# Low half of a transposed activation moved from VectorE to POOL, and three engines' orders laid out anew, in a pipelined attention and FFN kernel

## The edit

The low half of the landed x (`x_low_landed`) goes from VectorE to POOL, one half behind each of the two inverse roots of the second norm, which are issued one by one for this. On VectorE the first `hidden` comes ahead of the FFN addition, whose second half goes behind the first moments; the second half of the second norm goes behind `hidden(f, 3)`, and the block transpose of it ahead of `hidden(f, 4)`. On ScalarE the second half of u's high part goes behind `hid_high(g, 5)`, the first gate goes between the two squares, and `hid_high(f, 3)` ahead of the fifth gate. TensorE waits for the copies of w3 at the first down projection and no longer at the end of its first step.

```diff
--- before.py
+++ after.py
@@ -429,6 +429,9 @@
                     pe.wait_ge(hid_lo_last, n - (NU - 2) + 1)
                 else:
                     pe.wait_ge(hid_lo_ready, b * NU + n + 1)
+                if isinstance(b, int) and b == 0 and n == 0:
+
+                    pe.wait_ge(w3_copied, 3)
                 if n == HC:
 
                     pe.wait_ge(hid_hi_ready, b * (NU + 1) + NU + 1)
@@ -534,8 +537,6 @@
                 up(0, 4)
                 up(0, 5)
 
-                pe.wait_ge(w3_copied, 3)
-
             def step(a):
 
                 f, g = a - 1, a - 2
@@ -718,13 +719,14 @@
             def step(a, ahead):
                 f, g = a - 1, a - 2
                 z_high(a)
-                u_high(a)
+                u_high(a, (0,))
                 hid_high(g, 5)
+                u_high(a, (1,))
                 tail_stack(g)
                 x2_high_landed(f)
                 squares(a, 0)
+                gates(f, 0)
                 squares(a, 1)
-                gates(f, 0)
                 gates(f, 1)
                 hid_high(f, 0)
                 hid_high(f, 1)
@@ -735,8 +737,8 @@
                     x_high_landed(a + 1, 1)
                 gates(f, 3)
                 hid_high(f, 2)
+                hid_high(f, 3)
                 gates(f, 4)
-                hid_high(f, 3)
                 gates(f, 5)
                 hid_high(f, 4)
 
@@ -807,12 +809,6 @@
 
                     dve.wait_ge(x2T_landed, (b - 1) * 64)
                 turn_blocks(turned2, xn2).then_inc(turned2_ready, 1)
-
-            def x_low_landed(b, k):
-
-                dve.wait_ge(x_hi_ready, (b - 2) * KD + k + 1)
-                dve.tensor_tensor(in_order(xT_lo, k), landed_as(xT_raw, k), in_order(xT_hi, k).bitcast(F32),
-                                  ALU.subtract).then_inc(x_lo_ready, 1)
 
             def x2nd_low():
 
@@ -998,27 +994,23 @@
                 mask(a, 1)
                 if ahead:
                     turn1(a + 1)
+                hidden(f, 0)
                 add_ffn(g, (0,))
-                hidden(f, 0)
-                add_ffn(g, (1,))
                 hidden(f, 1)
                 add_half(a, 0)
                 half_stats(a, 0)
                 add_half(a, 1)
                 half_moments(a, 0)
+                add_ffn(g, (1,))
                 half_stats(a, 1)
-                if ahead:
-                    x_low_landed(a + 1, 0)
                 half_moments(a, 1)
                 hidden(f, 2)
                 norm2(a, 0)
+                hidden(f, 3)
                 norm2(a, 1)
                 if ahead:
-                    x_low_landed(a + 1, 1)
-                hidden(f, 3)
+                    turn2(a)
                 hidden(f, 4)
-                if ahead:
-                    turn2(a)
                 hidden(f, 5)
 
             first_step()
@@ -1055,8 +1047,8 @@
 
                 inv_std(b + 1, mv1, mv1_ready, (b + 1) * NB, veps1, veps1_ready, rstd1, rstd1_ready)
 
-            def inv_std2(b):
-                for h in range(2):
+            def inv_std2(b, halves=range(2)):
+                for h in halves:
                     inv_std(b * 2 + h, mv2, mv2_ready, b * NB + 2 * h + 2, veps2, veps2_ready, rstd2, rstd2_ready,
                             slice(2 * h, 2 * h + 2), up=FFN_UP)
 
@@ -1121,6 +1113,12 @@
                     lo, hi = COPIES12[n]
                     pool.tensor_copy(flat16[:, lo * P:hi * P], flat[:, lo * P:hi * P].bitcast(F32)).then_inc(w12_copied, 1)
 
+            def x_low_landed(b, k):
+
+                pool.wait_ge(x_hi_ready, (b - 2) * KD + k + 1)
+                pool.tensor_tensor(in_order(xT_lo, k), landed_as(xT_raw, k), in_order(xT_hi, k).bitcast(F32),
+                                   ALU.subtract).then_inc(x_lo_ready, 1)
+
             def first_step():
                 hid_low(0, 0)
                 at_low(1)
@@ -1148,7 +1146,12 @@
                 at_low(a)
                 hid_low(f, 0)
                 hid_low(f, 1)
-                inv_std2(a)
+                inv_std2(a, (0,))
+                if ahead:
+                    x_low_landed(a + 1, 0)
+                inv_std2(a, (1,))
+                if ahead:
+                    x_low_landed(a + 1, 1)
                 hid_low(f, 2)
                 hid_low(f, 3)
                 hid_low(f, 4)
```

## The program it belongs to

```python
def _layernorm(x, axis=-1, eps=1e-05):
    m = jnp.mean(x, axis=axis, keepdims=True)
    v = jnp.var(x, axis=axis, keepdims=True)
    return (x - m) / jnp.sqrt(v + eps)

def attn(x, w_attn, w_o):              # x 8x512x256, windows of W = 128 rows
    qkv = x @ w_attn.T
    q, k, v = jnp.split(qkv, 3, axis=-1)
    q = q / W
...
    sim = jnp.einsum('bwie,bwje->bwij', bq, bk2)   # own window and the one before
    sim = jnp.where(keep[None], sim, 0.0)
    attn = jnp.square(jax.nn.relu(sim))
    out = jnp.einsum('bwij,bwje->bwie', attn, bv2)
    return out.reshape(Bn, Tn, Dn) @ w_o.T

def ffn(x, w1, w2, w3):                # h = 704
    x1 = _bitlinear(x, w1)             # x @ _quantize(w).T
    x2 = _bitlinear(x, w2)
    hidden = jax.nn.sigmoid(x1) * x2
    return _bitlinear(hidden, w3)

x = x + attn(_layernorm(x), w_attn, w_o)
x = x + ffn(_layernorm(x), w1, w2, w3)
```

## The kernel as it stood

| | |
|---|---|
| median of 3 runs | 239.06 us (239.0 to 240.82) |
| profiled execution | 238.87 us, span 237.1 us |
| TensorE busy | 228.8 us (96%) |
| VectorE busy | 190.3 us (80%) |
| ScalarE busy | 126.8 us (53%) |
| POOL busy | 121.1 us (51%) |
| granted TensorE clock | full, 1.0 in every slice |

### One profiled run, no edit

One profiled execution on the slowest core, in us unless ns is written; L12 is line 12 of the kernel. 1 busy time (PEld: TensorE's weight loads), 2 busy tenths in 40 slices (PEclk: granted clock), 3 DMA queues, 4 the chain that ended last, 5 costly groups with the idle time before them and its releaser, 6 DMA issues.

```text
span 237.1 us, 4590 instructions
## 1 busy us (share of the span) xinstructions
PE 228.8 (96%) x1506; PEld 187.0 (79%) x1506; DVE 190.3 (80%) x387; ACT 126.8 (53%) x226; POOL 121.1 (51%) x141
## 2 busy tenths in 40 slices
PE   7899998998899999999999999999999999999994
PEld 7789788886797589767987699758977798769573
DVE  2789997799898898898898898898899855674353
ACT  2575657654354645556444735655545746355470
POOL 2720874957526744377326732575436804466350
PEclk9999999999999999999999999999999999999999
DMA  6973540000404221240306040321205030200202
GB/s 217 345 245 98 170 168 13 1 0 4 88 0 98 83 56 35 41 136 0 88 0 177 0 88 0 88 88 29 60 8 168 3 88 0 88 6 0 88 3 88
DMA packets 17646, 17.55 MB, mean 74 GB/s; under 512 B 1120, under 2 KB 17376, under 8 KB 17632
## 3 DMA queue, kind: packets, MB, share of 16 engines
q1 hardware_dynamic: 16816, 16.58, 24.8%
q10 hardware_dynamic: 816, 0.79, 1.0%
HBM read 7.41 MB, written 4.19 MB: 49 GB/s over the span
## 4 chain that ended last, share of the span: by engine, by line
PE 82%; DVE 9%; DMA 2%; POOL 2%; issue 2%; ACT 2%; SPq 0%; DVEq 0%
PE a_bank L337 32%; PE up L421 30%; PE d_bank L441 16%; DMA wat<-in_L_attn_w_attn_dram 2%; DVE xn L778 2%; PE d_bank L464 2%; DVE hid L888 1%; DVE z_lo L784 1%; DVE turned L792 1%; DVE above L928 1%; DVE below L928 1%; POOL at_lo L1074 1%; DVE stats L766 1%; POOL hid_lo L1067 1%; ACT x2T_hi L583 0%
## 5 line engine op out<-in xcount | busy, mean ns | idle before, releaser
L1067 POOL TENSOR_TENSOR hid_lo<-hid,hid_hi 128x512 f16<-128x512 f32 x39 | 52.1, 1345 | 33.2 <-ACT hid_hi L640 33.0
L421 PE MATMUL up<-x2T_hi,w12T 128*128 128x512 f32 x176 | 54.1, 425 | 0.6 <-ACT w12T L654 0.6
L888 DVE TENSOR_TENSOR hid<-up,gate 128x512 f32<-128x512 f32 (+1 forms) x48 | 32.6, 679 | 19.1 <-ACT gate L630 13.1
L421 PE MATMUL up<-x2T_lo,w12T 128*128 128x512 f16 (+1 forms) x176 | 46.6, 383 | 0.0
L630 ACT ACTIVATE gate<-up 128x512 f32<-128x512 f32 x40 | 23.8, 596 | 30.9 <-PE up L421 30.9
L421 PEld LDWEIGHTS up<-x2T_hi,w12T 128*128 128x128 f32 x176 | 31.9, 189 | 8.5 <-ACT w12T L654 0.8
L1074 POOL TENSOR_TENSOR at_lo<-sc_sq,at_hi 128x512 fp32r<-128x512 f32 (+1 forms) x16 | 19.2, 1226 | 33.0 <-ACT at_hi L622 33.0
L778 DVE TENSOR_SCALAR xn<-xs,mv,rstd 128x256 f32<-128x256 f32 (+1 forms) x64 | 31.5, 545 | 2.3 <-POOL rstd L1052 1.9
L640 ACT ACTIVATE hid_hi<-hid 128x512 fp32r<-128x512 f32 x40 | 25.2, 629 | 13.1 <-DVE hid L888 12.3
L421 PEld LDWEIGHTS up<-x2T_lo,w12T 128*128 128x128 f16 (+1 forms) x176 | 15.8, 109 | 20.5 <-issue 11.3
L441 PE MATMUL d_bank<-w3T,hid_hi 128*128 128x256 f32 x160 | 27.8, 294 | 0.0
(11 more groups left out here) (135 smaller groups left out, 527.3 us busy)
## 6 DMA issues: line engine op xcount, KB each, us to landing
xs<-in_L_attn_x_dram SPq DMA_DIRECT2D x7, 512.0 KB, 3.5
out_dram<-xs SPq DMA_DIRECT2D x7, 512.0 KB, 3.3
w_n<-turned SPq DMA_DIRECT2D x24, 128.0 KB, 2.7
wat<-turned SPq DMA_DIRECT2D x20, 128.0 KB, 2.7
w_n<-in_L_ffn_w_dram SPq DMA_DIRECT2D x2, 640.0 KB, 6.0
w_n<-in_L_ffn_w_dram SPq DMA_DIRECT2D x1, 704.0 KB, 8.2
wat<-in_L_attn_w_attn_dram SPq DMA_DIRECT2D x1, 512.0 KB, 5.5
out_dram<-xs SPq DMA_DIRECT2D x2, 256.0 KB, 2.1
```

Source lines behind the costliest of these rows:

```text
L421: last = pe.matmul(up_bank[n % 2][g][:, :], w[:, k, c, :], part[:, k, :], start=(lows == 0 and k == 0), stop=(lows == 1 and k == KD - 1))
L888: dve.tensor_tensor(hid[rows, n % 2, :], up_bank[n % 2][1 if n < HC else 0][rows, :], gate[rows, n % 2, :], ALU.mult).then_inc(hid_ready, 1)
L1067: pool.tensor_tensor(o, i, h.bitcast(F32), ALU.subtract).then_inc(hid_lo_ready, 1)
```

## Expected

The prediction took TensorE alone to bound the steady steps, at 26.04 us each. Two overlapping waits, together 0.45 us a step, 2.3 us over five steps, were added to 239.06 us: 241.3 us, range 238.8 to 244.0.

## Measured

Slower: a run takes 3.5% more time than it did.

The changed kernel took 248.55 us (median of 4 runs, 247.51 to 249.37), the kernel before 239.78 us beside it (4 runs, 239.0 to 240.82). The ratio is 1.035, with a 95% interval of 1.030 to 1.040: 3.5% slower, 8.8 us. Slower by over 1% had been given a chance of 0.45; the size was missed, since the range ended at 244.0 us.

The account below looks back on a forecast made before the run.

Parts of the forecast that it names:

- TensorE has nothing to gain in the steady steps: Steady steps: the chain of waits is TensorE alone, 26.04 us a step, so taking work off VectorE saves nothing.
- the later wait for the copies of w3 gains nothing: Step 2: z products starting earlier only wait later, as VectorE's z_lo starts only at 60.36; 0 us gained.
- the second square behind the first gate makes attention wait 0 to 0.3 us a step: ScalarE's squares end near 125.7, POOL's second at_lo near 126.8; attention's second half loses 0 to 0.3 us in six steps.
- low x on POOL comes 0.2 to 0.7 us late for the z products: POOL's low x ends at 134.5 to 134.9, z products want it for 134.39; 0.2 to 0.7 us lost in five steps.
- The lower end: POOL's second half of low x takes 1.3 us and ends at 134.5; 0.2 us lost a step.
- The upper end: POOL's second half of low x takes 1.6 us beside a busy VectorE, ending at 134.9; 0.7 us lost a step.
- The step that failed: VectorE's work is off TensorE's path, so the low half of x and later FFN addition save nothing by leaving or moving.
- POOL's slowing beside VectorE: On POOL, a half of low x takes 1.6 us instead of 1.3, as the hid_lo at 133.27 beside a busy VectorE.
- a forecast of 0.45 us a step: Loss taken for attention's wait and the z products' wait together, which overlap; over five steps 2.3 us.

## Review

### Why the prediction was wrong

The main cause of the 8.8 us: the second pair of the second layer norm's normalising operations on VectorE, which the change puts behind the fourth gated product, meets POOL's subtractions and takes 2.33 us where it takes 0.73 us alone. The block transpose (2.04 us), the fifth gated product, its high half and z_hi on ScalarE, and z_lo on VectorE follow one behind the other, and TensorE waits about 1.4 us a step for z_lo before the u products, which write the PSUM bank that z_lo is made from. With two of POOL's subtractions cut to 32 columns, and every order as changed, the pair took 0.73 us, the wait was gone, and the kernel took 240.25 us instead of 248.55 us.

Point by point:

- That TensorE has nothing to gain in the steady steps: right. A step was TensorE's own work, 26.04 us, and no step of any kernel here was shorter.
- That the later wait for the copies of w3 gains nothing, since z_lo is late by VectorE's own chain: right in the traces. The z products of step 2 start at 54.56 us after and at 55.21 us before, yet the u products start at 61.27 and 61.01 us. No run moved this wait alone.
- That the second square behind the first gate makes attention wait 0 to 0.3 us a step: right. The second at_lo (low half of the squared scores, on POOL) runs 131.03 to 132.05 in the trace after, and attention's products take 2.64 or 2.65 us instead of 2.51 us, 0.14 us a step. With low x on POOL and every order as before, the squares' too, attention had its old time again: 2.69 us from its first product to the next up product, against 2.83 us in the changed kernel. It is what is left when the main cause is taken away: six steps of it are 0.84 us, and with two of POOL's subtractions cut short the kernel was 0.8 us slower than the one before.
- That low x on POOL comes 0.2 to 0.7 us late for the z products: wrong. It ended at 139.57 us, and the z products started at 139.75, 0.26 us behind the start of the last up products, as before. The lower end was missed by little: from the end of the second low half of hidden to the end of low x it took 4.64 us, where the forecast had added up 4.8. The upper end stood on a slowed POOL, but low x took 1.28 us beside a busy VectorE too: POOL had begun first, and it was VectorE's operation that grew. There the forecast had put the slowing on the wrong engine.
- The step that failed: the forecast called VectorE's work off the path, concluded that nothing is saved there, and put what the new order on VectorE can cost at nothing, without a reason; its sum had waits for POOL alone. VectorE was off the path by a small margin only: before, the first half of z_lo ended at about 138.8 us, and the u products began at 139.14 us. The pair's 1.6 us more (2.33 against 0.73) in the queue ahead of z_hi and z_lo use up that 0.3 us and leave a wait of 1.3 us; 1.42 was measured. The forecast listed POOL's slowing beside VectorE (the low half of hidden that took 1.62 us where two took 2.55 us) and never asked the reverse, for the operation that the change moved next to POOL. The reverse stood in the trace before as well: four normalising operations of the first layer norm, begun 0.04 us behind POOL's low half of the tail, took 2.36 us, the first of them 1.39 us and the others 0.40 us each.

```profile
117.46 2.36 DVE L778 TENSOR_SCALAR xn<-xs,mv,rstd 128x256 f32 x4
```

```profile
117.42 1.29 POOL L1067 TENSOR_TENSOR tail_st<-hid,tail_hi 64x512 fp32r<-64x512 f32 x1 [0.73 <-ACT tail_hi L642]
```

- The size: a forecast of 0.45 us a step against 1.58 us measured. Of these, 1.42 us are the wait for z_lo, which was in no term of the sum, and 0.14 us attention.

That POOL simply has more work was the strongest rival. With low x back on VectorE and all orders as changed the kernel took 250.0 us, more than with it on POOL, and the pair took 2.27 us, so the load is not the cause. The new order alone is not the cause either, but it decides what the slow pair costs: with the pair short it cost nothing, and with only the transpose put back behind the fifth gated product the pair stayed at 2.33 us and the kernel took 242.42 us. And the old order doesn't save the move: with low x on POOL as the only edit to the kernel before, the four normalising operations took 3.65 us instead of 1.54 us, and the kernel took 244.19 us.

### What to carry to other kernels

When work goes to POOL, or an operation on VectorE is moved next to POOL's, look for VectorE operations whose inputs are all in SBUF (here the normalisation and the subtractions of two SBUF tensors) and ask what POOL runs in the same microsecond; price the first at the whole rest of POOL's instruction, and each further one at POOL's next instruction where POOL has one ready. Then follow VectorE's queue from there to the next thing that TensorE needs, a value or a PSUM bank set free: an engine off the path has a margin, and the margin is what has to be compared with the delay. An order with a long operation (a 2.04 us transpose) ahead of a product that another engine's queue waits for is safe only as long as everything ahead of it keeps its time.

### What the runs showed of the hardware

A normalising operation of 128x256 on VectorE (one fp32 tensor and two scalars per partition, all in SBUF) takes 0.73 us for two alone. Beside POOL's fp32 subtraction of 128x512 the first of two took 1.04 us and ended at 139.72 us, just behind POOL's at 139.57; the second took 1.37 us and ended at 141.01 us, just behind POOL's next one (139.53 to 140.87 us). In the trace before, where POOL had nothing ready behind its subtraction, only the first of four was long (1.39 us, the others 0.40). POOL's low x took 1.28 us beside the pair and 1.27 us for the half before it (135.98 us). The reverse is in the trace before: POOL's low half of hidden took 1.62 us at 133.27 us while VectorE had begun at 133.06 us, for 0.68 us, a subtraction with two operands in SBUF; the time from its end at 133.74 to POOL's at 134.89 is about one POOL subtraction. VectorE's additions that read PSUM kept their 0.68 us beside POOL (127.29 us, POOL from 127.15 to 129.70).

The Trainium skill, on the page "SBUF — State Buffer", section "SBUF: two separate sides", says that VectorE and GpSimd share one pair of ports as an exclusive lock, not as a split of bandwidth, where VectorE's operation runs in a mode that uses two ports or has two inputs in SBUF (the latter only against a GpSimd operation that reads SBUF): the one that starts first has it for its whole instruction, and "the other fully blocks". The traces agree, by VectorE's operations of 1.04 and 1.37 us that each ended just behind one of POOL's, and by the 1.62 us of POOL's. The page "VectorE: DVE Perf Modes", section "Mode 2×_2P — use both read ports for one tensor", gives the kind of operation that uses both ports, one tensor of SBUF with a constant, fp32 as well, at twice the rate. The trace before agrees in the rate: VectorE's comparison of one SBUF tensor with a scalar took 0.88 us for 128x1280 (at 18.63 us), where a subtraction of two SBUF tensors took 0.68 us for 128x512 (at 130.28 us).

A blocked operation shows in the trace as a long one, not as a wait: the pair has no idle time before it, and the table of waits names POOL nowhere for it. The chain of waits of the changed kernel led through POOL's queue (17% of the span), but does not tell a full queue from a collision: with low x taken off POOL the kernel took 250.0 us, and with two subtractions that met the pair cut to 32 columns 240.25 us.
